# Turning row blocks whole in float32 and splitting them into float16 halves behind the turn

**Profiler page.** The page is one execution under the profiler, slowest core; times in us unless marked ns, Lnnn a source line. Parts: engine busy times, 40 slices in busy tenths (PEclk is TensorE's granted clock), DMA queues, the critical chain, the costliest instruction groups (busy, mean ns, idle before and its releaser), DMA issues.

```text
span 262.1 us, 4574 instructions; the slowest of 8 cores (259.1 to 262.1 us)
## 1 busy us (share of the span) xinstructions
PE 214.0 (82%) x1748; PEld 120.4 (46%) x1748; DVE 186.2 (71%) x308; ACT 159.8 (61%) x267; POOL 102.4 (39%) x91
## 2 busy tenths in 40 slices
PE   2476796896799965969968898897968889999995
PEld 2344454665565422434436543443646544444441
DVE  5566879988699799585967986899887576134231
ACT  2559779975868933445666977596737763233220
POOL 2316735886337673241672610038834600000000
PEclk9858657557599996899979999999979999999999
DMA  5920422420054502740664470438444000100001
GB/s 133 291 75 3 161 83 81 163 81 3 0 163 160 163 0 58 267 159 1 174 221 167 146 247 9 158 106 235 144 171 153 3 1 3 40 0 3 0 0 40
DMA packets 9357, 26.63 MB, mean 102 GB/s; under 512 B 2406, under 2 KB 2662, under 8 KB 9336
## 3 DMA queue, kind: packets, MB, share of 16 engines
q1 hardware_dynamic: 8904, 26.31, 31.6%
q10 hardware_dynamic: 432, 0.04, 0.1%
HBM read 25.82 MB, written 0.52 MB: 101 GB/s over the span
## 4 chain that ended last, share of the span: by engine, by line
PE 43%; DVE 29%; ACT 16%; issue 7%; POOL 2%; DMA 2%; SPq 0%; ACTq 0%; DVEq 0%; POOLq 0%
PE pM L1330 18%; PE pO L1330 8%; DVE qst L816 5%; DVE w_big L778 5%; ACT w_big L477 4%; DVE acc L931 3%; ACT p L526 3%; PE pM L1320 3%; PE pT L1236 3%; ACT p_hi L523 3%; PE pT L1351 2%; PE pR L1248 2%; PE pM L1341 2%; DVE rows L856 2%; DVE bn L761 2%
## 5 line engine op out<-in xcount | busy, mean ns | idle before, releaser
L1330 PE MATMUL pM<-w_big,hid 128*128 128x512 f16 x360 | 90.2, 395 | 0.9 <-ACT y L559 0.4
L403 POOL TENSOR_TENSOR p_lo<-p,p_hi 128x512 f16<-128x512 f32 x44 | 56.2, 1288 | 44.9 <-ACT p L526 44.6
L1330 PEld LDWEIGHTS pM<-w_big,hid 128*128 128x128 f16 x360 | 34.2, 101 | 38.8 <-issue 5.5
L778 DVE SCALAR_TENSOR_TENSOR w_big<-stage,w_big 128x1024 f16<-128x1024 f32 x27 | 39.6, 1480 | 2.3 <-ACT w_big L477 2.1
L1236 PE MATMUL pT<-ident,qst 128*128 128x128 f16 x128 | 18.0, 252 | 22.7 <-DVE qT L795 9.9
L477 ACT ACTIVATE w_big<-stage 128x1024 f16<-128x1024 f32 x32 | 33.3, 1066 | 3.3 <-DMA stage<-in_weights 3.3
L523 ACT ACTIVATE p_hi<-pK 128x512 f16<-128x512 f32 x44 | 27.0, 614 | 10.5 <-PE pK L1269 4.7
L816 DVE TENSOR_REDUCE qst<-pR 128x2 f16<-128x512 f32 (+1 forms) x48 | 29.2, 645 | 5.5 <-PE pR L1256 2.7
L526 ACT ACTIVATE p<-pK 128x512 f32<-128x512 f32 x44 | 27.3, 620 | 0.0
L391 POOL TENSOR_TENSOR stage<-stage,wscale 128x1024 f32<-128x1024 f32 x8 | 17.3, 2164 | 24.7 <-ACT w_out L477 9.7
L1236 PEld LDWEIGHTS pT<-ident,qst 128*128 128x128 f16 x128 | 9.6, 106 | 33.3 <-DVE qst L816 16.7
(11 more groups left out here) (163 smaller groups left out, 375.4 us busy)
## 6 DMA issues: line engine op xcount, KB each, us to landing
stage<-in_weights SPq DMA_DIRECT2D x47, 512.0 KB, 4.1
x<-in_x SPq DMA_DIRECT2D x2, 256.0 KB, 5.2
out<-x SPq DMA_DIRECT2D x2, 256.0 KB, 2.0
sel<-in_sel SPq DMA_DIRECT2D x1, 320.0 KB, 10.3
ctx<-in_ctx SPq DMA_DIRECT2D x1, 128.0 KB, 2.3
ident<-in_ident ACTq DMA_DIRECT2D x1, 32.0 KB, 2.4
big_ident<-in_big_ident SPq DMA_DIRECT2D x1, 32.0 KB, 8.7
mask_row<-in_mask_row SPq DMA_DIRECT2D x1, 32.0 KB, 8.4
```

The costliest lines, as they stand in the source:

```text
L403: pool.tensor_tensor(p_lo[:, u % P_SLOTS], p32[:, u % RAW_SLOTS], p_hi[:, u % P_SLOTS], ALU.subtract).then_inc(plo_ok, 1)
L778: dve.scalar_tensor_tensor(weight_half(n, 1), stage[:, n % W_SLOTS], W_SCALE, weight_half(n, 0), ALU.mult, ALU.subtract).then_inc(w_ok[n % ...
L1330: ins = pe.matmul(to[:, 0:w.shape[-1]], cols[:, p, k, :], w[:, q, k, :], start=(first and k == 0 and i == 0), stop=(last and k == KC - 1 a ...
```

**Timings so far.**

| | us |
|---|---|
| time before, median of 3 | 275.46 (267.09 to 275.61) |
| time of the profiled execution | 263.89 |
| span of its slowest core | 262.1 |
| TensorE busy | 214.0 (82%) |
| VectorE busy | 186.2 (71%) |
| ScalarE busy | 159.8 (61%) |
| GpSimd busy | 102.4 (39%) |

**Computes.**

```python
x = x + tanh(g_xattn[0]) * L0_xattn(layernorm(x), ctx, ctx)   # 32 heads of 16, 8 key groups
x = x + tanh(g_ffn[0])   * L0_ffn(layernorm(x), ...)          # 8 experts 512x512, top 2, then out_w
x = x + tanh(g_xattn[1]) * L1_xattn(layernorm(x), ctx, ...)   # 16 heads of 32, Wq, Wkv, causal, Wout
x = x + tanh(g_ffn[1])   * L1_ffn(layernorm(x), ...)          # silu(gate) * up, 2048 inner, then down

def L0_ffn(x):
    probs = softmax(x @ router_w + router_b)
    gates = top-2 probabilities, normalised, at their experts
    out = sum over e of gates[e] * gelu(x @ expert_w[e] + expert_b[e])
    return out @ out_w + out_b

def L1_ffn(h):
    gate, up = split(h @ w_gate_up)
    return (silu(gate) * up) @ w_down
```

**Patch.** The source block in float32 is turned as it is, in four transposes against a float32 identity, into a new PSUM bank `pT32`. ScalarE then writes the high half from that bank (rounding to float16), and VectorE the low half (the bank less the high half), both already turned. `rows_high`, `rows_low` and their waits are gone. The attention's output gets a buffer of its own (`att32`), `h32` is two buffers in turn, GpSimd makes the float32 identity once, and the calls stand elsewhere in the engines' orders: the low halves follow the turn. The order of the turns and the count of products are the same; `turn_bank` still waits for every turn before, though the bank is another.

```diff
-            def rows_high(name, src, scale=1.0):
-                k = ROWS_AT[name]
-                if k >= 1:
-                    act.wait_ge(t_done, T_AT[ROWS_ORDER[k - 1]] + 1)
-                act.activation(rows_like(0, src), src, ACT.Copy, scale=scale).then_inc(rows_hi, 1)
-            def turned_out(name, dst):
+            def turned_out(name, dst, scale=1.0):
                 turned(name)
-                src = pT[:, :].rearrange("p (a k t) -> p a k t", a=2, t=P)
-                for part, ok in enumerate((t_half, t_out)):
-                    act.activation(dst[:, part], src[:, part], ACT.Copy).then_inc(ok, 1)
+                act.activation(dst[:, 0], turned32(), ACT.Copy, scale=scale).then_inc(t_half, 1)
...
-            def rows_low(name, src):
-                dve.wait_ge(rows_hi, ROWS_AT[name] + 1)
-                dve.tensor_tensor(rows_like(1, src), src, rows_like(0, src), ALU.subtract).then_inc(rows_lo, 1)
+            def turned_low(name, dst, scale=1.0):
+                dve.wait_ge(t_half, ROWS_AT[name] + 1)
+                dve.scalar_tensor_tensor(dst[:, 1], turned32(), scale, dst[:, 0],
+                                         ALU.mult, ALU.subtract).then_inc(t_out, 1)
...
             accumulate(0, 7)
-            rows_low(("mix", 0), acc[:, 0, :])
             gates_a(1)
+            com_low(("mix", 0))
             gates_b(1)
...
             for m in range(FM):
-                gated(1, m)
-                h_low(1, m)
+                gated_a(1, m)
+                if m >= 1:
+                    h_low(1, m - 1)
+                gated_b(1, m)
+            h_low(1, FM - 1)
             last_update(1)
...
             def turn_rows(name):
-                pe.wait_ge(rows_lo, ROWS_AT[name] + 1)
-                to = turn_bank(name)
-                for part in range(2):
-                    for k in range(KC):
-                        ins = pe.transpose(to[:, (part * KC + k) * P:(part * KC + k + 1) * P],
-                                           rows[:, part, k * P:(k + 1) * P], ident[:, :])
+                kind = name[0]
+                if ROWS_AT[name] == 0:
+                    pe.wait_ge(ident32_ok, 1)
+                if kind == "hid":
+                    pe.wait_ge(xn_ok, name[1] + 1)
+                    source = xn[:, norm_input(name[1]), :]
...
+                turn_bank(name)
+                for k in range(KC):
+                    ins = pe.transpose(pT32[:, k * P:(k + 1) * P], source[:, k * P:(k + 1) * P], ident32[:, :])
                 ins.then_inc(t_done, 1)
```

More of the change, by code:

```diff
@@ L156, in build @@
     ctx = sb("ctx", [P, ST, L], F32)
-    ident = sb("ident", [P, P], F16)
+    ident, ident32 = sb("ident", [P, P], F16), sb("ident32", [P, P], F32)
     big_ident, mask_row, mask_key = (sb(n, [P, P], F16) for n in ("big_ident", "mask_row", "mask_key"))
@@ L186, in build @@
     rec = sb("rec", [P, H0], F32)
-    rows = sb("rows", [P, 2, E], F16)
+    att32 = sb("att32", [P, E], F32)
     hid = sb("hid", [P, ST, 2, KC, P], F16)
@@ L205, in build @@
         w_d2 = sb("w_d2", [P, 2, KC, E], F16, early)
-    th, sg, h32 = y[:, 0, :], y[:, 1, :], y[:, 2, :]
+    th, sg, h32 = y[:, 0, :], y[:, 1, :], (y[:, 2, :], y[:, 3, :])
     sb("tenants", [P, 3 * 4096], F16)
     bias_raw, bias_hi = acc[:, 0, :], com[:, 0].rearrange("p k t -> p (k t)")
-    o32 = oall1[:, :, 0:D1]
     w_d = [w_out[:, :, :, :], w_q[:, :, :, :], w_d2[:, :, :, :],
@@ L223, in build @@
         pMT = [ps(f"pMT{k}", [P, 2 * E], F16, early) for k in range(2)]
+        pT32 = ps("pT32", [P, E], F32, early)
     pM = [ps(f"pM{k}", [P, E], F32) for k in range(2)]
@@ L250, in build @@
     q1_zero, q1_const, q1_hi, q1_dup = (sem(n) for n in ("q1_zero", "q1_const", "q1_hi", "q1_dup"))
-    rows_hi, rows_lo = sem("rows_hi"), sem("rows_lo")
+    ident32_ok = sem("ident32_ok")
     bias_zero, bias_hi_ok, bias_ok, rw_hi, rw_ok = (sem(n) for n in (
@@ L270, in bank, with turned32 @@
         return pM[M_AT[name] % 2]
-    def rows_like(part, src):
-        return rows[:, part] if len(src.shape) == 2 else rows[:, part].rearrange("p (h d) -> p h d", d=src.shape[2])
+    def turned32():
+        return pT32[:, :].rearrange("p (k t) -> p k t", t=P)
     def product_read(engine, name):
@@ L429, in _ @@
             pool.memset(bias_raw, 0.0).then_inc(bias_zero, 1)
+            pool.wait_ge(ident_in, 16)
+            pool.tensor_copy(ident32[:, :], ident[:, :]).then_inc(ident32_ok, 1)
             pool.wait_ge(wscale_ok, 1)
@@ L526, in exps @@
                 act.activation(p32[:, u % RAW_SLOTS], pK[u % 2][:, :], ACT.Exp, scale=scale).then_inc(exp_done, 1)
-            def rows_high(name, src, scale=1.0):
-                k = ROWS_AT[name]
-                if k >= 1:
-                    act.wait_ge(t_done, T_AT[ROWS_ORDER[k - 1]] + 1)
-                act.activation(rows_like(0, src), src, ACT.Copy, scale=scale).then_inc(rows_hi, 1)
-            def hid_high(k):
-                act.wait_ge(xn_ok, k + 1)
-                rows_high(("hid", k), xn[:, norm_input(k), :], X_SCALE)
-            def turned_out(name, dst):
+            def turned_out(name, dst, scale=1.0):
                 turned(name)
-                src = pT[:, :].rearrange("p (a k t) -> p a k t", a=2, t=P)
-                for part, ok in enumerate((t_half, t_out)):
-                    act.activation(dst[:, part], src[:, part], ACT.Copy).then_inc(ok, 1)
+                act.activation(dst[:, 0], turned32(), ACT.Copy, scale=scale).then_inc(t_half, 1)
             def hid_out(k):
-                turned_out(("hid", k), hid[:, norm_input(k)])
+                turned_out(("hid", k), hid[:, norm_input(k)], X_SCALE)
             def com_out(name):
@@ L587, in q1_high @@
                 product_high(("q", st), q1[:, st, :, 0:D1], Q1_SCALE / (X_SCALE * W_SCALE), q1_hi)
[L589 to L595, removed]
             def gate_tanh(st, m):
@@ L602, in gate_tanh @@
                 act.activation(th, bank(("gate", st, m))[:, :], ACT.Tanh, scale=0.5 / (X_SCALE * W_SCALE)).then_inc(th_ok, 1)
-            def h_high(st, m):
-                product_read(act, ("up", st, m))
-                rows_high(("h", st, m), h32)
             act.wait_ge(wscale_ok, 1)
@@ L649, in _ @@
                     act.activation(rw[:, 0], rw_raw[:, :, :], ACT.Copy, scale=W_SCALE).then_inc(rw_hi, 1)
-                if i == FIRST_EXPERT - 2:
-                    hid_high(2)
                 if i == FIRST_EXPERT - 1:
@@ L658, in _ @@
                 splits("step", i)
-                if i == UNITS0 + 1:
-                    hid_high(3)
                 if i == UNITS0:
@@ L670, in _ @@
             gelu(0, 7)
-            mix_high(0)
             com_out(("mix", 0))
@@ L676, in _ @@
             splits("expert", 1, 0)
-            hid_high(4)
             gelu(1, 1)
@@ L697, in _ @@
                 splits("slot", 0, s)
-            att_high(0)
             raw_gelu(1, 5)
@@ L703, in _ @@
             splits("expert", 1, 6)
-            mix_high(1)
             splits("expert", 1, 7)
             com_out(("mix", 1))
-            hid_high(5)
             hid_out(5)
@@ L710, in _ @@
             gate_tanh(0, 0)
-            hid_high(6)
             splits("mix", 1)
             hid_out(6)
-            h_high(0, 0)
             gate_tanh(0, 1)
@@ L726, in _ @@
                     q2_out(n0 + s - 2)
-                if s == 1:
-                    h_high(0, 1)
                 if s == 2:
@@ L732, in _ @@
                     h_out(0, 1)
-                if s == 5:
-                    h_high(0, 2)
                 if s == 6:
@@ L738, in _ @@
                 splits("slot", 1, s)
-            att_high(1)
+            com_out(("att", 1))
             splits("tail", 1)
-            com_out(("att", 1))
-            h_high(0, 3)
             h_out(0, 3)
-            hid_high(7)
             hid_out(7)
@@ L747, in _ @@
                 gate_tanh(1, m)
-                h_high(1, m)
-                h_out(1, m)
+                if m >= 1:
+                    h_out(1, m - 1)
+            h_out(1, FM - 1)
         @block.vector
@@ L850, in divide1, with com_low, h_low @@
                 dve.wait_ge(rec1_ok, st + 1)
-                dve.tensor_tensor(o32, oall1[:, :, 0:D1], rec[:, 0:H1].unsqueeze(2).to_broadcast([P, H1, D1]),
-                                  ALU.mult).then_inc(o32_ok, 1)
-            def rows_low(name, src):
-                dve.wait_ge(rows_hi, ROWS_AT[name] + 1)
-                dve.tensor_tensor(rows_like(1, src), src, rows_like(0, src), ALU.subtract).then_inc(rows_lo, 1)
-            def hid_low(k):
-                dve.wait_ge(rows_hi, ROWS_AT["hid", k] + 1)
-                dve.scalar_tensor_tensor(rows[:, 1], xn[:, norm_input(k), :], X_SCALE, rows[:, 0],
-                                         ALU.mult, ALU.subtract).then_inc(rows_lo, 1)
+                if st >= 1:
+                    dve.wait_ge(t_done, T_AT["att", st - 1] + 1)
```

(64 more changed lines are left out.)

**Outcome.** Faster: a run takes 3.3% less time than it did.

| | before | after |
|---|---|---|
| median time, us | 271.16 (264.45 to 275.61, 6 runs) | 256.34 (255.89 to 258.7, 6 runs) |
| ratio, 95% interval | | 0.967 (0.962 to 0.971) |
| span of the slowest core in the profile, us | 262.1 | 254.5 |

Several of the six runs of before were disturbed by a slower state of the chip, among them two of the three behind the 275.46 us that stood ahead of the prediction; the ratio leaves them out, and by it about 265 us became 256 us, 8.8 us less.

What follows compares the result with a forecast made beforehand. Up to about 208 us a chain hopping between all engines was taken to bound the kernel, then TensorE alone. Gains of 3 + 3 + 2 less 1 made 7 us off 275.46, so 268.5 us, between 259 and 277 us.

Steps and rivals of the forecast that it cites:

- the first term of the sum: Starting time of the kernel before, 275.46 us, from which the predicted gain of 7 us was taken.
- High and low half leave the chain ahead of the turn, worth 6 us: Ahead of turns: 3 us kept of 5.0 us at two places, plus 3 us at some four turns in the middle.
- ScalarE is relieved of 22 us, worth 2 us on the chain: ScalarE loses 18 operations of 0.64 us and 18 of 0.59 us; 2 us gained where the chain passes through it.
- VectorE's late subtraction costs 1 us: In the middle, VectorE frees the single turn bank behind its queue of weight splits; 1 us given back.
- A float32 transpose costs twice a float16 one, so the turn stays as it is: At each turn, four float32 transposes were taken to last as long as eight float16 ones: no gain, no loss.
- The strongest way to the other side: Fourfold float32 transpose price (8 us more on TensorE) and late subtractions holding the bank: 282 us; slower by over 2%: 0.15.

**Why the direction was right, the time out of the range and the cause mostly another.**

**The result.** The change took 3.3% (ratio 0.967, 0.962 to 0.971), some 8.8 us of about 265 us. Faster by over 2% had been given a chance of 0.52.

**The step that put the time out of the range.** It was the first term of the sum, the time of the kernel before. The prediction took 7 us off 275.46 us and came to 268.5 us, between 259 and 277 us. Measured were 256.34 us. The gain had been put at 7 us and was 8.8 us, which alone would have left the time in the range. But the kernel before takes about 265 us and not 275.46 us. The table before had runs from 267.09 to 275.61 us and a profiled execution of 263.89 us beside them, and every term of the gain came from the trace of that execution. Over six runs the kernel before came down to 264.45 us. With 7 us off 265 us the forecast would have been 258 us.

**The main cause.** The split that stood ahead of the turn cost time in three ways, and the runs measure each by giving it back to the changed kernel:

| given back to the changed kernel | ratio to the kernel before | step |
|---|---|---|
| nothing | 0.967, and 0.971 in a second measurement | |
| two copies per turn on ScalarE, waiting for nothing | 0.979 | 2 to 3 us |
| and the first copy waits for the row block, in ScalarE's queue | 0.992 | 3.5 us |
| and a 4-column subtraction on VectorE waits for that copy, and the turn for the subtraction | 1.002 | 2.8 us |

With all three the kernel takes the time of before. No step stands clear of the others in size, but the first two, both of them ScalarE's, make up 5.6 to 6.6 us, two thirds to three quarters of the gain. Of these the 3.5 us are what the prediction did not name. ScalarE works through its queue in order, so a high half whose rows were not ready held back the weight halves, exponentials and copies that need nothing of those rows. At one place the weight halves began 0.49 us behind the operation ahead of them in the changed kernel, 1.01 us behind it with a copy between that waits for nothing, and 2.54 us with a copy that waits. In the trace of before ScalarE stood 23.8 us in that way (11.3 us for normalised rows, 8.1 us for inner rows, 4.4 us for the attention's output). After the change the first that reads a row block is TensorE. The step of 2 to 3 us for the work alone is the least certain: its interval (0.972 to 0.985) overlaps that of the changed kernel's second measurement (0.963 to 0.979).

**"High and low half leave the chain ahead of the turn, worth 6 us."** The prediction kept 3 of 5.0 us at two turns and put 3 us on some four others. The operations left the chain as said: at one place TensorE's wait of 0.72 us for the low half went to nothing. Its price was probably put too high. A chain of 0.8 us ahead of most of the 18 turns, at no more work on ScalarE and hardly any on VectorE, cost 2.8 us. Before it was 1.3 us at most turns, which makes 4.6 us if the cost grows in step (2.8 x 1.3 / 0.8; an estimate). The interval of the 2.8 us is wide enough to reach 6 us in the same way. And the two turns that gave the 5.0 us were unusual ones: their low halves took 1.83 and 2.01 us, against 0.69 us in most places, and both ran beside an elementwise operation of GpSimd, as did every low half that took over 0.69 us. At the first of them the stretch did not go away but passed to a small operation of the router, which took 1.71 us. Out of PSUM no low half was stretched any more; what that is worth, no run takes apart.

**"ScalarE is relieved of 22 us, worth 2 us on the chain."** This term was put too low. ScalarE's busy time fell by 18.3 us. Its work alone was worth 2 to 3 us, but with the standing of its queue it was 5.6 to 6.6 us, and this second part is what the term lacked.

**"VectorE's late subtraction costs 1 us."** Seen at one place: the high half of block 0's expert sum was out at 112.60 us and the low half began at 114.16 us, behind the router's small operations, so the next weight load of the product stood 0.82 us. No run parts this from the rest.

**"A float32 transpose costs twice a float16 one, so the turn stays as it is."** It came out so: four take 0.44 us where eight took 0.45 us. The tail, which TensorE alone ends, moved by 0.5 to 0.8 us, where the prediction had put nothing. But twice was a choice between once and four times with no row behind it, and so in part luck. The Trainium skill, in TensorE: Matmul & The Clock Gate (section Terms), says that weight loads and matmuls have a transpose mode that is four times faster for FP32. No run here shows a float32 transpose without that mode; beside a float16 one the price was double.

**The sum of 7 us against 8.8 us.** That these are close is luck in part too. Two errors stood against each other: too little for ScalarE, by about 4 us, and probably too much for the chain ahead of the turn.

**The strongest way to the other side.** It asked for transposes at four times the price and late subtractions that hold up the bank, and put the end at 282 us. The first did not come. What it would have cost, a run with every transpose made twice shows: a ratio of 0.992, which is 5.7 to 6.7 us for 8 us more of TensorE's time. So the gain would have been nearly gone, but even a turn of 0.88 us left the kernel below the time of before. Nor do its terms add up to 282 us: 8 us on top of the forecast of 268.5 us give 276.5 us, and no price stood on the late subtractions.

**What stays open.** Copies into spare space stand in for the real high halves. They were added to the changed kernel with its new order of operations and its second buffer for the inner rows; what these two are worth by themselves was not measured, and a gain from the one could hide a loss from the other. The steps were added in one order only, and the ratios of the table come from three measurements on more than one chip, each beside the kernel before.

**What to carry to other kernels.**

An operation that waits at the head of an in-order queue costs what everything behind it loses, and not only its own time: look for an engine's long waits for data that only one of its operations needs, and let the engine that needs the data anyway be the first to wait. When a preparation can be made on either side of a transpose, behind it is the better side if the turn of the unprepared data costs no more; check that price for the data type at the stretch that TensorE alone bounds. Before you take an operation's time from one place on the chain, look at the same operation elsewhere: here it took 0.69 us in most places and 1.83 and 2.01 us in the two that were read. And take a predicted gain off the time of the execution whose trace gave the terms, or off the lowest runs, not off a median whose range is wider than the gain.

**What the runs showed of the hardware.**

- A float32 transpose of 128x128 at a granted clock of 1.00 took 0.44 / 4 = 0.11 us in a row of four, a float16 one 0.45 / 8 = 0.056 us (both in the tail). The float32 weight load took 141 ns against 98 ns for float16. The Trainium skill, in TensorE: Matmul & The Clock Gate (section Weight-path perf modes — Fast Weight Load (FWL) and DoubleRow), says that fast weight load is on when the number of weights is 128 and the input is not FP32. The two durations agree with that, though no run here separates it from other causes.
- A copy out of PSUM of 128x512 on ScalarE took 0.60 us from float32 and 0.59 us from float16. VectorE's subtraction took 0.69 us with its source in float32 PSUM, as it did at the median from SBUF.
- A VectorE subtraction of 128x512 with both sources in SBUF took 0.87 to 2.01 us in the five places where an elementwise operation of GpSimd ran beside it, and 0.68 to 0.69 us in the other 13. A 4-column one took 0.34 to 1.30 us there in place of 0.16 us. With one source in PSUM it took 0.68 to 0.69 us beside GpSimd too, in three places on each of three cores.
